# Two cross-attention stages as one sequence of 64 half tiles, with a turned value product and scores on row tiles of 64

**Profile.** The page is one execution under the profiler, slowest core; times in us unless marked ns, Lnnn a source line. Parts: engine busy times, 40 slices in busy tenths (PEclk is TensorE's granted clock), DMA queues, the critical chain, the costliest instruction groups (busy, mean ns, idle before and its releaser), DMA issues. The chain is left out here.

```text
span 6051.2 us, 75900 instructions
## 1 busy us (share of the span) xinstructions
PE 5511.8 (91%) x25424; PEld 2859.8 (47%) x25424; DVE 2560.9 (42%) x4175; ACT 1684.1 (28%) x2196; POOL 1241.9 (21%) x888
## 2 busy tenths in 40 slices
PE   9999979979999899799977888748999999999999
PEld 4444456644445444444434555533444444444444
DVE  3252334344443232455522333364555555455554
ACT  1010023322211100333312222113434444444443
POOL 1010023311112000000021111142333333333333
PEclk9999989989999899999988889759999999999999
DMA  1010011131012222889861000229878764854546
GB/s 52 16 41 7 17 61 45 37 93 37 16 28 70 89 104 83 211 196 216 179 232 68 30 30 30 82 77 339 282 257 278 247 229 148 281 180 155 175 155 229
DMA packets 440922, 771.64 MB, mean 128 GB/s; under 512 B 68082, under 2 KB 210934, under 8 KB 440260
## 3 DMA queue, kind: packets, MB, share of 16 engines
q1 hardware_dynamic: 379588, 725.35, 36.4%
q0 software_dynamic: 34304, 44.13, 3.8%
q10 hardware_dynamic: 26880, 0.19, 0.3%
HBM read 577.27 MB, written 116.79 MB: 115 GB/s over the span
## 5 line engine op out<-in xcount | busy, mean ns | idle before, releaser
L2527 PE MATMUL ex_ps<-ex_w,ex_xT 128*64 128x512 f32 x5376 | 1228.2, 599 | 15.9 <-DVE ex_w L2411 15.8
L2411 DVE COPY ex_w<-ex_shelf 128x4096 f32 x336 | 770.4, 2293 | 518.6 <-PE ex_ps L2527 378.3
L2462 ACT ACTIVATE ex_w<-ex_shelf 128x4096 f32 x168 | 607.8, 3618 | 1044.9 <-PE ex_ps L2543 1010.2
L2527 PEld LDWEIGHTS ex_ps<-ex_w,ex_xT 128*64 128x64 f32 x5376 | 373.6, 137 | 652.6 <-issue 610.1
L2543 PE MATMUL ex_ps<-ex_w,ex_hT 128*64 128x256 f32 x5376 | 610.5, 380 | 5.5 <-ACT ex_hT L2478 3.8
L2381 POOL DMA_INDIRECT out<-ex_y,ex_ix_out x168 | 288.2, 1716 | 1176.2 <-DVE ex_ix L2399 800.2
L2543 PEld LDWEIGHTS ex_ps<-ex_w,ex_hT 128*64 128x64 f32 x5376 | 389.4, 137 | 270.4 <-issue 99.9
L2364 POOL DMA_INDIRECT ex_x<-moe_xn,ex_ix x168 | 410.2, 2442 | 96.6 <-issue 50.4
L1288 PE MATMUL ff_ps<-ff_w,ff_hT 128*128 128x512 f32 x768 | 347.7, 596 | 0.8 <-DVE ff_w L1170 0.8
L1445 PE MATMUL pr_ps<-pr_w,pr_xT 128*128 128x512 f32 x768 | 337.5, 597 | 5.1 <-DMA pr_bias<-L_attn_bq 5.1
L1243 ACT ACTIVATE ff_gT<-ff_ps,ff_bet,ff_gam 128x128 f32<-128x128 f32 x384 | 144.3, 460 | 457.4 <-PE ff_ps L1296 457.3
(11 more groups left out here) (269 smaller groups left out, 7365.8 us busy)
## 6 DMA issues: line engine op xcount, KB each, us to landing
ex_shelf<-L_ffn_w SPq DMA_DIRECT2D x128, 2048.0 KB
ex_shelf<-L_ffn_wo SPq DMA_DIRECT2D x64, 2048.0 KB
cv_gt<-cv_g SPq DMA_DIRECT2D x320, 128.0 KB, 3.4
cv_vt<-cv_v SPq DMA_DIRECT2D x256, 128.0 KB, 4.2
ff_x<-x SPq DMA_DIRECT2D x16, 1024.0 KB
at_low<-x SPq DMA_DIRECT2D x8, 1024.0 KB
x<-at_acc SPq DMA_DIRECT2D x8, 1024.0 KB, 4.2
xa_x<-x SPq DMA_DIRECT2D x8, 1024.0 KB
```

The lines of the kernel that those rows point to most:

```text
L2411: dve.tensor_copy(w_s[n][:, :], pick(shelf[n], buf)).then_inc(w_set[n].sem, 1)
L2462: act.activation(w_s[2][:, :], pick(shelf[2], buf), ACT.Copy).then_inc(w_set[2].sem, 1)
L2527: mm = pe.matmul(ps[q * G:(q + 1) * G, which, 0:FQ], xT[:, p % 2, k, :], wu[which][:, k, q * FQ:(q + 1) * FQ], start=k == 0, stop=k == KD - 1)
```

**Starting point.**

- median of 3 runs: 6044.27 us (6037.9 to 6046.19)
- profiled execution: 6053.26 us, its span 6051.2 us
- TensorE (PE) busy: 5511.8 us, 91%
- VectorE (DVE) busy: 2560.9 us, 42%
- ScalarE (ACT) busy: 1684.1 us, 28%
- GpSimd (POOL) busy: 1241.9 us, 21%
- xa: first scores to last value product start: 816.8 to 1222.6 us
- xb: first scores to last output projection start: 3273.7 to 3875.4 us
- mask add, maximum on VectorE, one half tile: 800 ns, 795 ns
- reciprocal of 8 sums, scaling of 256 values: 208 ns, 424 ns

**Reference program.**

```
B, S, D, H, HD, SK = 2, 2048, 512, 16, 32, 77
# layer 0, mask of ones
q, k, v = split(layernorm(x) @ Wq.T + bq), split(ctx @ Wk.T + bk), split(ctx @ Wv.T + bv)
scores  = q * HD**-0.5 @ k^T + (1 - mask) * -10000
x       = x + merge(softmax(scores) @ v)
...
# layer 1, no biases, causal: row i of a sequence sees context rows 0..i
scores  = where(tril(ones(2048, 77)), q @ k^T / sqrt(HD), -inf)
x       = x + merge(softmax(scores) @ v) @ Wo.T
```

**Patch.** Both stages are written as one straight sequence of 64 half tiles (g from 0 to 63, across chunks) in place of a loop over chunks. The keys stand in blocks of two heads; a score matmul takes 64 of the 128 rows, and four of them, on two row tiles, take the place of two. In the value product the values are the weights, 77 x 32, and the turned probabilities move, 128 columns; a second set of matmuls with ones as weights gives the sums, repeated over the 32 rows of each head. The result stands turned: the second stage projects it directly, and the first stage turns it back. The reciprocal is over 256 columns. In the second stage the mask is added only for the first tile of each of the two sequences, and the subtraction goes from GpSimd to VectorE. In the first stage the residual sum goes from GpSimd to VectorE. x has three buffers, x and the identity are loaded first, and the turning of the first chunk no longer stands behind a wait for the prepared keys and values.

```diff
-    LT, LV = 2, 3
-    LF = 3 if wo is None else 2
-    q_steps = [LF + TJ + (m if wo is None else m // 2) for m in range(KD)]
-    STEPS = U + LV if wo is None else U + 7
+    G = NC * U
+    NT = NC * TJ
+    LT, LV, LO = 2, 3, 6
...
-        kblk = st.sb("kblk", [P, B, KD, W4])
-        v1 = st.sb("v1", [SK, B, H, HD + 1])
...
+        kblk = st.sb("kblk", [P, B, KD, 2 * SK])
+        v_s = st.sb("v", [SK, B, D])
+        ones = st.sb("ones", [SK, HD])
...
+        masked = lambda g: not gated or (g // U) % CB == 0 and (g % U) // 2 == 0
+        adds = lambda g: sum(1 for i in range(g + 1) if masked(i))
+        turn_step = lambda c, t: (c - 1) * U + 1 + t
+        q_step = lambda c, m: (c - 1) * U + 5 + m // 2 * 2
...
+            sp.dma_start(ident[:, :], ident_d).then_inc(ident_in, 16)
+            load_x(0)
+            for dst, src in ((ctxT, ctxT_d), (wk_s, wk), (wv_s, wv)):
+                sp.dma_start(dst[:, :, :], weight_view(src)).then_inc(kv_in, 16)
...
+            def score(g):
+                c, u = g // U, g % U
+                dve.wait_ge(s_mm, g + 1)
+                if g >= 4:
+                    dve.wait_ge(p_mm, g - 3)
+                s3 = s_sb[:, g % 4]
+                raw = ps[:, 0:2, 0:W4].rearrange("p m (h s) -> p m h s", h=4)
+                s4 = s3.rearrange("p (m h) s -> p m h s", m=2)
+                if masked(g):
+                    if not gated:
+                        dve.wait_ge(mask_set, c + 1)
+                    elif g == 0:
+                        dve.wait_ge(mask_in[0], 16)
+                    row = mask[:, c % 2 if not gated else 0, u // 2]
+                    dve.tensor_tensor(s4, raw, row.unsqueeze(1).unsqueeze(1).to_broadcast([P, 2, 4, SK]), ALU.add).then_inc(add_done, 1)
+                    dve.wait_ge(add_done, adds(g))
+                if g >= 2:
+                    dve.wait_ge(sub_done, g - 1)
+                if masked(g):
+                    dve.tensor_reduce(mx[:, g % 2], s3, AX.X, ALU.max).then_inc(max_done, 1)
+                else:
+                    dve.tensor_reduce(mx[:, g % 2].rearrange("p (m h) -> p m h", m=2), raw, AX.X, ALU.max).then_inc(max_done, 1)
+                if gated:
+                    dve.wait_ge(max_done, g + 1)
+                    top = mx[:, g % 2].rearrange("p (m h) -> p m h", m=2).unsqueeze(3).to_broadcast([P, 2, 4, SK])
+                    dve.tensor_tensor(s4, s4 if masked(g) else raw, top, ALU.subtract).then_inc(sub_done, 1)
...
+            def evict(v):
+                T, half = v // 2, v % 2
+                dve.wait_ge(pv_mm, v + 1)
+                if v >= 2:
+                    dve.wait_ge(o_done, v - 1)
+                dve.reciprocal(rec[:, half], ps[:, 4, 2 * P:]).then_inc(rec_done, 1)
+                dve.wait_ge(rec_done, v + 1)
+                if half == 0 and T >= 2:
+                    dve.wait_ge(o_mm, T - 1)
+                dve.tensor_tensor(oT[:, T % 2, 2 * half:2 * half + 2, :].rearrange("p k t -> p (k t)"), ps[:, 4, 0:2 * P], rec[:, half],
+                                  ALU.mult).then_inc(o_done, 1)
+
+            def add_rows(T):
+                c, t = T // TJ, T % TJ
+                dve.wait_ge(o_mm, T + 1)
+                if t == 0 and c >= 2:
+                    dve.wait_ge(stored[c % 2], 16 * (c // 2))
+                bank = 6 + wide_at["out", T] % 2 if gated else 5
+                dve.tensor_tensor(y[:, c % 2, t, :], ps[:, bank, :], x[:, c % XR, t, :], ALU.add).then_inc(y_done, 1)
...
+            for g in range(G + LO + 2):
+                c, u = g // U, g % U
+                if g > LO and (g - 1 - LO) % 2 == 0 and (g - 1 - LO) // 2 < NT:
+                    add_rows((g - 1 - LO) // 2)
+                if g < G:
+                    score(g)
+                    if u < TJ and c + 1 < NC:
+                        normalise(c + 1, u)
+                if 0 <= g - LV < G:
+                    evict(g - LV)
+                if g < G and u == U - 1:
+                    if c + 1 < NC:
+                        ready_mask(c + 1)
+                    if c + 2 < NC:
+                        stats(c + 2)
...
         @block.tensor
...
+            def score(g):
+                c, u = g // U, g % U
+                j, half = u // 2, u % 2
+                pe.wait_ge(q_done, part(c, 2 * half + 1))
+                if g:
+                    if gated:
+                        pe.wait_ge(sub_done, g)
+                    else:
+                        pe.wait_ge(add_done, g)
+                for mm in range(2):
+                    m = 2 * half + mm
+                    for o in range(2):
+                        rows = slice(o * P // 2, (o + 1) * P // 2)
+                        i = pe.matmul(ps[:, o, mm * 2 * SK:(mm + 1) * 2 * SK], qT[rows, c % 2, m, j * P:(j + 1) * P], kblk[rows, c // CB, m, :],
+                                      start=True, stop=True)
+                i.then_inc(s_mm, 1)
+
+            def turn_p(v):
+                pe.wait_ge(exp_done, v + 1)
+                if v:
+                    pe.wait_ge(pT_done, v)
+                for h in range(HB):
+                    i = pe.transpose(ps[0:SK, 2 + h // 4, (h % 4) * P:(h % 4 + 1) * P], s_sb[:, v % 4, h, :], ident[:, :])
+                i.then_inc(p_mm, 1)
+
+            def read(v):
+                b, half = v // (U * CB), v % 2
+                pe.wait_ge(pT_done, v + 1)
+                if v:
+                    pe.wait_ge(o_done, v)
+                for part_of in range(2):
+                    for k in range(2):
+                        at = (2 * part_of + k) * P
+                        for h in range(4):
+                            head = half * HB + 4 * k + h
+                            w = ones[:, :] if part_of else v_s[:, b, head * HD:(head + 1) * HD]
+                            i = pe.matmul(ps[h * HD:(h + 1) * HD, 4, at:at + P], w, pT[:, v % 2, h // 2 * 4 + 2 * k + h % 2, :], start=True, stop=True)
+                i.then_inc(pv_mm, 1)
+
+            def put(T):
+                pe.wait_ge(o_done, 2 * T + 2)
+                if gated:
+                    n = wide_at["out", T]
+                    if n >= 2:
+                        pe.wait_ge(*freed(wide, n - 2))
+                    for k in range(KD):
+                        i = pe.matmul(ps[:, 6 + n % 2, :], oT[:, T % 2, k, :], wo_s[:, k, :], start=k == 0, stop=k == KD - 1)
+                else:
+                    n = side_at["out", T]
+                    pe.wait_ge(*freed(side, n - 1))
+                    for k in range(KD):
+                        i = pe.transpose(ps[:, 5, k * P:(k + 1) * P], oT[:, T % 2, k, :], ident[:, :])
+                i.then_inc(o_mm, 1)
...
-                    if u < U:
-                        j, half = u // 2, u % 2
-                        pe.wait_ge(*add_done(c, u))
-                        for mm in range(2):
-                            m = 2 * half + mm
-                            i = pe.matmul(ps[:, mm, 0:W4], qT[:, p, m, j * P:(j + 1) * P], pick(kblk, b)[:, m, :], start=True, stop=True)
-                        i.then_inc(s_mm.sem, 1)
...
-                        for h in range(HB):
-                            i = pe.matmul(ps[:, 4, h * (HD + 1):(h + 1) * (HD + 1)], pT[:, v % 2, h, :],
-                                          pick(v1, b)[:, (v % 2) * HB + h, :], start=True, stop=True)
-                        i.then_inc(pv_mm.sem, 1)
...
+            for g in range(G + LO + 1):
+                if g < G:
+                    score(g)
+                if 0 <= g - LT < G:
+                    turn_p(g - LT)
+                for c in range(1, NC):
+                    for t in range(TJ):
+                        if turn_step(c, t) == g:
+                            turn(c, t)
+                if 0 <= g - LV < G:
+                    read(g - LV)
...
+                if g >= LO and (g - LO) % 2 == 0 and (g - LO) // 2 < NT:
+                    put((g - LO) // 2)
```

**After the run.** Faster: a run takes 4.1% less time than it did.

The kernel after the change takes 5797.5 us (median of 4 runs, 5792.24 to 5799.01), against 6042.18 us before: a ratio of 0.9594, 95% interval 0.9577 to 0.961, 245 us less.

What follows compares the result with a forecast made beforehand. TensorE was taken to bound both stages. Half tiles of 5.5 us (first, 48 us less) and about 7.25 us (second, 116 us less), plus perhaps 10 us at the heads, gave 5870 us, range 5800 to 5955.

Steps and rivals of the forecast that it cites:

- the term for boundaries, waits and the clock: Per half tile: some 0.35 us of waits in the first stage; second stage 8.7 of 9.06 us, the rest chunk drain.
- the cheaper passes: Both stages, TensorE: scores 1.12 to 0.6 us, value product 1.71 to 1.3; output turning adds 0.25 first, saves 0.25 second.
- The scores: Score matmuls of each half tile, both stages: two row tiles overlap, so 1.12 us falls to about 0.6.
- The value product: Each half tile, both stages: 1.71 us falls to 1.3; 0.88 if all four column tiles overlap, weight loads probably hold back.
- VectorE: Both stages: rises from under 45% busy to some 3.5 us a half tile, staying under TensorE on average.
- The head: Start of both stages: earlier x and turning may give 10 us.
- The slower end: Narrow passes keep 0.11 us each: value product 3.5 us, kernel about 6110 us; chance of slower 0.03.

**Why the direction was right and the size too small.**

A half tile is 128 tokens with 8 of the 16 heads; each stage has 64 of them, in 8 chunks of 8. Stage times are taken from the last mark of the stage ahead to the first load of the stage behind.

**The main cause** is the straight sequence across chunks, not the cheaper matmuls. A kernel with the sequence, but with the old scores and the old value product, took 5854.86 us against 6047.95 for the kernel before in the same batch of runs: 193 us of gain (60.7 in the first stage, 132.1 in the second), where the whole change has 257.0 between the profiled executions. With the same passes on TensorE as before, its idle time in the steady stretch of the second stage fell from 84 to 3 us and its busy time from 496 to 461 us; in the first, idle time fell from 38 to 1 us and busy time from 362 to 346. So of the 193 us some 117 are idle time, 52 are shorter busy time, and 20 are the earlier first scores of both stages. In the second stage the shorter busy time goes with the granted clock, 0.91 before and 0.99 with the sequence. In the first, where the clock only went from 0.97 to 0.99, the clock is worth about 7 of the 16 us (an estimate, 0.02 of 362); where the rest comes from was not separated. The three x buffers and the order of the loads belong to the sequence here. The subtraction moved from GpSimd and the fewer mask adds of the second stage are part of that kernel too. What they are worth by themselves was not tried, so of the second stage's 132 us not all is shown to be the sequence; the first stage had neither of the two and gained its 60.7 us without them.

**What cost so much at a boundary.** Loading both x and the mask of the next chunk early, in the kernel before, brought 36 us (6010.98 us), 26.3 between the marks of the second stage. Putting only the drain steps back into the kernel after (seven steps between chunks in the second stage, three in the first) cost 125 us (5922.91 us), 69.4 of them in the second stage, and the granted clock of the first stage was 0.86 in place of 1.00. The emptying and refilling of the chain from scores to outputs is thus the larger part, the waits for loads the smaller. If these parts simply add up, some 24 us of the second stage's 132.1 are left beside 69.4, 26.3 and 12.6 for the earlier first scores; the subtraction, the mask adds and the interplay of the parts share them. The clock by the rows: after TensorE's idle stretch of 8.91 us four score passes took 2.42 us and eight transposes 1.91, at a granted clock of 0.50, the lower of the two levels of 1.2 and 2.4 GHz; in the steady part they took 1.28 and 1.04 at 1.00. The Trainium skill, page "TensorE: Matmul & The Clock Gate", section "HAM oscillation — how this bites in real kernels", tells of a loop in which a wait in each round sends the clock down each time, so that the price is paid once per tile and not once; the rows agree, since six of the seven boundaries have an idle stretch of 8.86 to 10.05 us with scores of 2.42 us behind it.

**The step that failed** is the term for boundaries, waits and the clock, which was sized far too small. The prediction put the passes of a half tile of the second stage at 8.0 us, 8.7 with the clock, out of 9.06, and so left 0.36 us, 23 us in all, for the drains. Its own terms add up to 7.7 (5.7 + 1.76 + 0.25), and they count the projection and turning of eight chunks, where the first chunk's stand ahead of the sequence (0.25 us a half tile). Measured, with the sequence alone, value products start 7.18 us apart, so that the boundaries and their clock held 1.9 us per half tile, some 120 us. The prediction then carried 0.7 us of clock and waits on into the new second stage (6.5 to 7.25 us). With 12 us idle in 412, nearly nothing was left of them, and half tiles follow each other every 6.37 us: 56 of the 83 us by which the gain between the profiled executions exceeds the forecast's 174. For the first stage it kept 0.5 us of clock and waits (5.0 to 5.5). There the sequence alone brought a half tile from 6.26 to 5.45 us and the whole change to 5.28, another 14 of the 83 us; the head, below, is 9 more.

**Where it was near, it was by luck.** By its own terms the prediction gave the cheaper passes some 119 us (0.68 and 1.18 us a half tile) and all the rest 55. Measured on top of the sequence, the passes brought 64 us (7.0 and 57.2), and the sequence with its head 193. In the first stage 48 us were forecast and 67.7 came, but the forecast had 44 of them from the passes, which brought 7.0.

**The scores** were to fall from 1.12 to 0.6 us, 33 us a stage. They fell to 0.73, some of it came back in the transposes behind them, and with the old scores put back the stages were 3.9 and 7.1 us longer. The two row tiles do overlap (eight passes in 0.73 us), but the term was too large by a factor of six, 66 us for both stages against 11.

**The value product** was put at 1.3 us, on the guess that weight loads hold 32 narrow passes back. It takes 1.01, 32 ns a pass. Between the kernel with the old scores alone and the one with both old forms lie 50.1 us in the second stage, where the turning of the result falls away too, and only 3.1 us in the first.

**VectorE** was to stay under TensorE, at some 3.5 us a half tile. It was busy for 276 us in the first stage and 286 in the second, 4.3 and 4.5 us a half tile. A reciprocal of 256 columns costs 1.75 us, where 8 columns cost 208 ns, and 64 x 1.54 = 99 us more in each stage. On average VectorE did stay under TensorE (276 of 339 us, against 310), and still it held it back half tile by half tile. With a reciprocal of 32 columns (358 ns) the first stage is 31.9 us shorter than after and the second 11.3, and TensorE's idle time in the first stage falls from 29 to 5 us. This is why both narrower forms together brought only 7.0 us there. The Trainium skill, page "TensorEngine Tiling (Array Packing)", section "PSUM Bottleneck", warns that once tiling has made TensorE faster, emptying PSUM may become the bottleneck; the first stage agrees, with 15.2 us of TensorE's waits for the scaled value product.

**The head** was right in kind and small in size: 19 us in place of 10 (first scores 62.2 us behind the previous stage's last mark before and 54.4 after in the first stage, 65.9 and 54.5 in the second).

**The slower end** did not come: each narrow pass would have had to keep the pace of 0.11 us, and took 0.032. By the prediction's own terms that end would have lain near 6150 us, 128 x 2.2 above 5870, and not at 6110.

**What to carry to other kernels.**

Before pricing passes, divide a stage by its steps and compare with the sum of the groups' starts: what is left is the boundary, and it holds idle time and slower passes after it. A loop whose body drains pays for both in each round; one sequence across chunks, with the moved subtraction and the fewer mask adds, was worth three times the narrower matmuls here. An engine that is idle for a fifth of a stage can still hold another back, as VectorE did in the first stage. When a sum is made by a matmul with ones and comes out repeated, price the reciprocal over all the columns first.

**What was not expected of the hardware.**

- A reciprocal on VectorE costs 6.2 ns a column, (1751 - 358) / (256 - 32), where a scaling of 256 columns from the same bank takes 424 ns in all. The Trainium skill, page "VectorE: DVE Perf Modes", section "First, the fixed hardware budget", says that reciprocal runs as an iterated divide with a repeat count of 8. At the 0.96 GHz of that page's section "Specifications", and with one cycle for each repeat, that would be 8.3 ns a column, an estimate; the trace has 6.2. So a column does cost several cycles, but fewer than the estimate has, and no run here shows the repeats themselves.
- Passes of 77 x 32 weights and 128 moving columns on four column tiles follow each other every 32 ns (32 in 1.01 us), each with its own weight load of 110 ns; the loads overlap with each other and with the passes.
- Narrow scores made the transposes behind them start later: 1.03 us to the next group, against 0.97 behind the wide ones. Why was not tried.
